# Reciprocal square roots by a power on GpSimd, and one GpSimd accumulator for the softmax sums of an attention of 16 heads

### What does this kernel compute?

```python
def layernorm(x, g, b):                      # layer 0, before the queries and before the feed-forward; EPS = 1e-5
    mu = jnp.mean(x, axis=-1, keepdims=True)
    var = jnp.var(x, axis=-1, keepdims=True)
    return (x - mu) * jax.lax.rsqrt(var + EPS) * g + b
def rms_norm(x, w):                          # five times in layers 1 to 3; EPS = 1e-6
    var = jnp.mean(x * x, axis=-1, keepdims=True)
    return w * (x * jax.lax.rsqrt(var + EPS))
# layer 0
qn = layernorm(x, ln_q_g, ln_q_b)
q = qn @ Wq * scale
k, v = jnp.split(media @ Wkv, 2, axis=-1)    # 1601 rows of context
sim = jnp.einsum('bhid,bhjd->bhij', q, k)
sim = jnp.where(media_mask[:, None, None, :], sim, neg_inf)
attn = jax.nn.softmax(sim, axis=-1)
out = jnp.einsum('bhij,bhjd->bhid', attn, v)
x = x + jnp.tanh(attn_gate) * (out @ Wo)
h = layernorm(x, ln_ff_g, ln_ff_b)
x = x + jnp.tanh(ff_gate) * (jax.nn.gelu(h @ W1, approximate=False) @ W2)
```

### Which lines change?

The power: VectorE still computes mean and variance, writes variance plus epsilon to `rs[:, 0]` and raises a semaphore; GpSimd raises it to the power in `rs[:, 1]`, which is set to -0.5 once, into `rs[:, 2]`, and VectorE waits for that. GpSimd's program has the seven powers at fixed places between its other work; the first stands ahead of the fill of the key rows at the start of a batch. In the RMS norms the square of the mean is added by one instruction for each of two row tiles.

The sums: GpSimd adds all 13 tiles of a pair in one accumulator, VectorE none, and TensorE's sum over the partitions takes one matmul for each head instead of two. ScalarE waits only for GpSimd before it writes a slot again. `normalise` waits for its own last product before it writes `rec` again.

```diff
-ADD_DVE = (5, 7, 9, 11)
-ADD_POOL = tuple(kt for kt in range(KT) if kt not in ADD_DVE)
 FF = 1024
 NEG = -1e30
+EPS = (1e-5, 1e-5, 1e-6, 1e-6, 1e-6, 1e-6, 1e-6)
 CONSTS = 9
...
             with pool.Fori(0, B) as b:
+                def rsqrt(n):
+
+                    pool.wait_ge(var_ready.handle, var_ready.at(b, n + 1))
+                    pool.sem_inc(passed.handle, 1)
+                    pool.tensor_tensor(rs[:, 2], rs[:, 0], rs[:, 1], ALU.pow).then_inc(rstd_ready.handle, 1)
+                    pool.wait_ge(rstd_ready.handle, rstd_ready.at(b, n + 1))
+                    pool.sem_inc(passed.handle, 1)
+
+                rsqrt(0)
                 pool.wait_ge(batch_ready.handle, batch_ready.at(b))
...
                     i = b * PAIRS + p
-                    for n, kt in enumerate(ADD_POOL[1:]):
+                    for n, kt in enumerate(range(1, KT)):
                         pool.wait_ge(p_exp.handle, p_exp.at(i, kt + 1))
...
+                rsqrt(1)
                 pool.wait_ge(wo_mm.handle, wo_mm.at(b))
...
                     pool.tensor_tensor(knl[:, c], knf[:, c], r32(knh[:, c]), ALU.subtract).then_inc(kn_low.handle, 1)
+                for n in (2, 3):
+                    rsqrt(n)
                 pool.wait_ge(gate_mm.handle, gate_mm.at(b * 2))
...
                     pool.memset(r32(qb2[k][:]), 0.0).then_inc(qb_init.handle, 1)
+                for n in (4, 5, 6):
+                    rsqrt(n)
...
                             act.wait_ge(add_pool.handle, add_pool.at(i, 0))
-                            act.wait_ge(add_dve.handle, add_dve.at(i, 0))
                         else:
                             act.wait_ge(pv_mm.handle, pv_mm.at(i, kt - 3))
-                            if kt - 4 in ADD_DVE:
-                                act.wait_ge(add_dve.handle, add_dve.at(i, summed(kt - 4)))
-                            else:
-                                act.wait_ge(add_pool.handle, add_pool.at(i, summed(kt - 4)))
+                            act.wait_ge(add_pool.handle, add_pool.at(i, summed(kt - 4)))
                         act.activation(prob[:, kt % 4], ST[kt % 2][:], ACT.Exp, scale=HD0 ** -0.5).then_inc(p_exp.handle, 1)
...
                     pe.wait_ge(add_pool.handle, add_pool.at(i))
-                    pe.wait_ge(add_dve.handle, add_dve.at(i))
                     for h in range(2):
-                        for k in range(2):
-                            m = mm(PV[64 * h:64 * h + 64, NT:2 * NT], ones[:, 0:64], acc[:, k, h * NT:(h + 1) * NT], k == 0, k == 1)
+                        m = mm(PV[64 * h:64 * h + 64, NT:2 * NT], ones[:, 0:64], acc[:, 0, h * NT:(h + 1) * NT])
                     m.then_inc(sum_mm.handle, 1)
...
             clink(tt(wckl[:], wck[:], r32(wckh[:]), ALU.subtract))
+            clink(dve.memset(rs[:, 1], -0.5))
             clink(dve.tensor_copy(posf[:], posi[:]))
...
-                def rstd(x, eps, rms):
-
-                    v, half, y, w = rs[:, 0], rs[:, 1], rs[:, 2], rs[:, 3]
+                def rstd(x, rms, n):
+
                     for t in range(TT):
...
                     if rms:
-                        link(tt(v, mv[:, :, 0], mv[:, :, 0], ALU.mult))
-                        link(dve.scalar_tensor_tensor(v, v, eps, mv[:, :, 1], ALU.add, ALU.add))
-                    else:
-                        link(ts(v, mv[:, :, 1], eps, None, ALU.add, ALU.bypass))
-                    dve.tensor_scalar(half, v, -0.5, None, ALU.mult)
-                    link(dve.tensor_scalar(w.bitcast(I32), v.bitcast(I32), 1, None, ALU.logical_shift_right))
-                    link(dve.tensor_scalar(y.bitcast(I32), w.bitcast(I32), -1.0, 1597463007.0, ALU.mult, ALU.add))
-                    for _ in range(3):
-                        link(tt(w, y, y, ALU.mult))
-                        link(tt(w, w, half, ALU.mult))
-                        link(dve.scalar_tensor_tensor(y, w, 1.5, y, ALU.add, ALU.mult))
+                        for t in range(TT):
+                            m = dve.tensor_scalar(mv[:, t, 1:2], mv[:, t, 0:1], mv[:, t, 0:1], mv[:, t, 1:2], ALU.mult, ALU.add)
+                        link(m)
+                    ts(rs[:, 0], mv[:, :, 1], EPS[n], None, ALU.add, ALU.bypass).then_inc(var_ready.handle, 1)
+                    dve.wait_ge(rstd_ready.handle, rstd_ready.at(b, n + 1))
...
                     dve.wait_ge(sum_mm.handle, sum_mm.at(i))
+                    if p:
+                        dve.wait_ge(norm.handle, norm.at(i - 1))
                     dve.reciprocal(rec[:], PV[:, NT:2 * NT]).then_inc(recip.handle, 1)
...
-                    def add(kt):
-                        n = ADD_DVE.index(kt)
-                        dve.wait_ge(p_exp.handle, p_exp.at(i, kt + 1))
-                        if n == 1:
-                            dve.wait_ge(sum_mm.handle, sum_mm.at(i, 0))
-                            tt(acc[:, 1], prob[:, ADD_DVE[0] % 4], prob[:, kt % 4], ALU.add).then_inc(add_dve.handle, 1)
-                        else:
-                            dve.wait_ge(add_dve.handle, add_dve.at(i, n - 1))
-                            tt(acc[:, 1], acc[:, 1], prob[:, kt % 4], ALU.add).then_inc(add_dve.handle, 1)
-
                     if p:
...
                         max_part(i + 1, 1)
-                    add(7)
                     if more:
                         max_part(i + 1, 3)
-                    add(9)
                     if more:
                         split_low(p + 2)
-                    add(11)
                     if more:
...
```

More of the change, by code:

```diff
@@ L291, in program @@
         krows_ready = sig("krows_ready")
-        chain = sig("dve_chain", 158)
+        chain = sig("dve_chain", 74)
+        var_ready, rstd_ready = sig("var_ready", len(EPS)), sig("rstd_ready", len(EPS))
         x_in, xt_mm, xt_read = sig("x_in", 7), sig("xt_mm", 7), sig("xt_read", 7)
@@ L301, in program @@
         st_mm, p_exp, pv_mm = sig("st_mm", KT), sig("p_exp", KT, primed=True), sig("pv_mm", KT, primed=True)
-        add_pool, add_dve = sig("add_pool", len(ADD_POOL) - 1, primed=True), sig("add_dve", len(ADD_DVE) - 1, primed=True)
+        add_pool = sig("add_pool", KT - 1, primed=True)
         pv_out, sum_mm, recip, norm = sig("pv_out", primed=True), sig("sum_mm", primed=True), sig("recip", primed=True), sig("norm")
@@ L349, in summed @@
         def summed(kt):
-            return max(1, ADD_DVE.index(kt)) if kt in ADD_DVE else max(1, ADD_POOL.index(kt))
+            return max(1, kt)
         def half_bank(k):
@@ L1286, in _ @@
         def _(dve):
-            prime(dve, add_dve, q_lo, max_read, recip, m1_read, qk_read, ms_read, ss_set, cn_read, done)
+            prime(dve, q_lo, max_read, recip, m1_read, qk_read, ms_read, ss_set, cn_read, done)
             count = [0]
@@ L1329, in _, with normed @@
                 turn[0] = b
-                def normed(x, eps, rms, k):
-                    rstd(x, eps, rms)
+                def normed(x, rms, k, n):
+                    rstd(x, rms, n)
                     for t in range(TT):
@@ L1370, in _ @@
                 dve.memset(mrow[96:97, S2:SK], NEG).then_inc(batch_ready.handle, 1)
-                normed(x0, 1e-5, False, 0)
+                normed(x0, False, 0, 0)
                 dve.wait_ge(xt_mm.handle, xt_mm.at(b, 1))
@@ L1506, in _ @@
                                               x0[:].rearrange("p t d -> p (t d)"), ALU.mult, ALU.add))
-                normed(xb, 1e-5, False, 1)
+                normed(xb, False, 1, 1)
                 dve.wait_ge(xt_mm.handle, xt_mm.at(b, 2))
@@ L1557, in memory_layer @@
                     link(dve.scalar_tensor_tensor(gth[:], gz[:], 0.5, xa[:], ALU.mult, ALU.add))
-                    rstd(gth, 1e-6, True)
+                    rstd(gth, True, 2 if l == 0 else 6)
                     for t in range(TT):
@@ L1580, in by_expert @@
                     return tt(xo, x, xe, ALU.subtract)
-                normed(xb, 1e-6, True, 3)
+                normed(xb, True, 3, 3)
                 link(scaled(3, W_IN))
@@ L1637, in _ @@
                 link(tt(xa[:].rearrange("p t d -> p (t d)"), X[0][:, 0:512], xb[:].rearrange("p t d -> p (t d)"), ALU.add))
-                normed(xa, 1e-6, True, 4)
+                normed(xa, True, 4, 4)
                 scaled(4, W_CROSS).then_inc(xt_read.handle, 1)
@@ L1668, in _ @@
                 link(tt(xb[:].rearrange("p t d -> p (t d)"), X[0][:, 0:512], xa[:].rearrange("p t d -> p (t d)"), ALU.add))
-                normed(xb, 1e-6, True, 5)
+                normed(xb, True, 5, 5)
                 link(scaled(5, W_POST))
```

### Where does the old version spend its time?

How to read it: one execution, slowest core, us unless ns; L and a number is a source line. 1 busy time by engine, 2 the same in 40 slices (tenths; PEclk the granted TensorE clock), 3 DMA queues, 4 the chain that set the end, 5 groups by cost and what they waited for, 6 DMA issues and landing times.

```text
span 2481.1 us, 36903 instructions
## 1 busy us (share of the span) xinstructions
PE 2054.5 (83%) x12060; PEld 1495.6 (60%) x12060; DVE 1440.0 (58%) x2443; ACT 923.9 (37%) x1714; POOL 577.1 (23%) x520
## 2 busy tenths in 40 slices
PE   3999787988499978798849997879875998787986
PEld 2766575547366657555736666755564665674555
DVE  6777345753677634574377763467437776346733
ACT  1554122551255413255125441326413554131731
POOL 2555210000265511000035551100004555010000
PEclk9999898799699989889969998978996999897998
DMA  4000201001000010100110001010011000101000
GB/s 164 12 8 9 100 1 56 23 1 40 30 10 8 37 71 1 77 1 1 40 30 10 11 35 70 1 77 1 1 40 30 10 10 35 70 1 77 1 1 5
DMA packets 17634, 74.76 MB, mean 30 GB/s; under 512 B 2321, under 2 KB 9745, under 8 KB 13969
## 3 DMA queue, kind: packets, MB, share of 16 engines
q1 hardware_dynamic: 16272, 68.51, 7.5%
q10 hardware_dynamic: 1152, 3.67, 0.4%
HBM read 71.12 MB, written 1.05 MB: 29 GB/s over the span
## 4 chain that ended last, share of the span: by engine, by line
PE 63%; DVE 21%; issue 10%; ACT 5%; DMA 1%; DVEq 0%; SPq 0%; POOL 0%; ACTq 0%; POOLq 0%
PE x L744 25%; PE pv L744 17%; PE st L744 13%; PE mi L744 6%; DVE max_parts L1418 4%; DVE rstd_work L1301 1%; DVE prob_sums L1626 1%; ACT k_hi_lo L542 1%; DVE k_hi_lo L1301 1%; PE x L765 1%; DVE q_lo_shift L1427 1%; ACT probs L578 1%; DVE rstd_work L1362 1%; DVE max_cross L1651 1%; DVE bn_stats L1345 1%
## 5 line engine op out<-in xcount | busy, mean ns | idle before, releaser
L578 ACT ACTIVATE probs<-st 128x512 f32<-128x512 f32 x416 | 228.6, 596 | 346.7 <-PE st L744 344.9
L487 POOL TENSOR_TENSOR prob_sums<-prob_sums,probs 128x512 f32<-128x512 f32 x224 | 288.1, 1286 | 221.4 <-ACT probs L578 202.6
L1651 DVE TENSOR_REDUCE max_cross<-x 128x1 f32<-128x512 f32 x384 | 238.7, 682 | 73.5 <-PE x L744 71.3
L1418 DVE TENSOR_REDUCE max_parts<-x 128x1 f32<-128x832 f32 x256 | 248.7, 1014 | 15.1 <-PE x L744 13.4
L744 PE MATMUL st<-q_hi_hi,k_hi_lo 128*128 128x256 f32 x832 | 232.1, 310 | 14.8 <-DVE q_lo_shift L1427 14.8
L744 PE MATMUL pv<-probs,v 128*64 128x256 f32 x1664 | 230.9, 396 | 3.7 <-DVE recip_sum L1433 3.7
L744 PEld LDWEIGHTS st<-q_hi_hi,k_hi_lo 128*128 128x128 f32 x832 | 160.0, 192 | 93.5 <-issue 85.8
L744 PE MATMUL st<-q_lo_shift,k_hi_rows 128*128 128x256 f32 x832 | 210.9, 285 | 0.0
L444 POOL TENSOR_SCALAR k_hi_rows<-probs,const_cols 64x1664 fp32r<-64x1664 f32 x16 | 26.4, 1661 | 756.6 <-DVE probs L1370 756.3
L744 PE MATMUL x<-ck_stack,cq_blocks 128*128 128x512 f32 (+1 forms) x512 | 194.6, 446 | 2.6 <-DVE max_cross L1651 0.6
L744 PE MATMUL x<-k_hi_rows,q_hi 128*128 128x416 f32 x512 | 147.1, 385 | 28.6 <-DVE max_parts L1418 13.6
(11 more groups left out here) (278 smaller groups left out, 4333.7 us busy)
## 6 DMA issues: line engine op xcount, KB each, us to landing
w_gate_up<-in_wgu SPq DMA_DIRECT2D x4, 3072.0 KB, 10.1
w_ff<-in_w SPq DMA_DIRECT2D x8, 1024.0 KB, 6.7
w_qk<-in_wqk SPq DMA_DIRECT2D x4, 2048.0 KB, 8.9
w_pair<-in_w SPq DMA_DIRECT2D x32, 192.0 KB, 2.3
w_down<-in_wdn SPq DMA_DIRECT2D x4, 1536.0 KB, 13.4
w_dense<-in_wd SPq DMA_DIRECT2D x4, 1024.0 KB, 12.0
mask_ints<-in_mask SPq DMA_DIRECT2D x4, 832.0 KB, 4.4
ctx_t_raw<-in_ctxT SPq DMA_DIRECT2D x4, 832.0 KB, 6.3
```

The costliest lines, as they stand in the source:

```text
L487: pool.tensor_tensor(acc[:, 0], acc[:, 0], prob[:, kt % 4], ALU.add).then_inc(add_pool.handle, 1)
L578: act.activation(prob[:, kt % 4], ST[kt % 2][:], ACT.Exp, scale=HD0 ** -0.5).then_inc(p_exp.handle, 1)
L1418: dve.tensor_reduce(mxs[:, qt, h, half:half + 1], X[n % 2][:].rearrange("p (c n) -> p c n", c=2)[:, :, 0:QUART], AX.XY, ALU.max).then_inc( ...
L1651: t = dve.tensor_reduce(mxc[:, qt, h, c:c + 1], bank, AX.X, ALU.max)
```

### What were the times without the change?

| | |
|---|---|
| Time, median of 3 runs (lowest, highest) | 2481.84 us (2481.72, 2484.37) |
| The profiled execution: its time, its span | 2482.91 us, 2481.1 us |
| Busy in the span: TensorE, VectorE, ScalarE, GpSimd | 2054.5, 1440.0, 923.9, 577.1 us |
| Chain that ended last, by engine | TensorE 63%, VectorE 21%, issue 10%, ScalarE 5%, DMA 1% |
| Mean granted clock of TensorE | 0.9 of full speed |

### What was expected?

TensorE was taken to bound the first attention, with the normalisations on the path while it idles or warms up. 2482 us less 27 (pairs) and 41 (normalisations) gave 2414 us, range 2386 to 2446.

### What happened to the run time?

The edit saved 2.6% of the run time.

| | before | changed |
|---|---|---|
| Time, median (lowest to highest), us | 2482.48 (2481.72 to 2484.37) | 2418.67 (2411.62 to 2422.48) |
| Ratio to before, 95% interval | | 0.9739, 0.9715 to 0.9762 |
| The profiled execution: its time, its span, us | 2482.91, 2481.1 | 2419.39, 2417.6 |
| Busy: TensorE, VectorE, ScalarE, GpSimd, us | 2054.5, 1440.0, 923.9, 577.1 | 2026.3, 1302.0, 922.8, 775.8 |

The changed kernel is 63.8 us faster, 2.6%. Its page: busy time, share of the span and instructions of each engine (PE is TensorE, PEld its weight load, DVE VectorE, ACT ScalarE, POOL GpSimd), the chain that ended last by engine, and two groups of GpSimd's instructions (count, busy us, mean ns of one, idle before them).

A forecast was written before the change was run, and what follows sets the result against it.

The forecast's parts named there:

- 41 was forecast: Seven normalisations with the power on GpSimd: 12 us a batch less, 48 in four, less 7 for other engines: 41 us.
- 27 was forecast: First attention, all additions on GpSimd and halved matmuls over the sums: 0.85 us less per pair, 27 us for 32 pairs.
- The matmuls over the sums are halved, 0.55 us a pair: First attention: the change halves TensorE's matmuls over the sums, 1.09 us per pair on the path, so 0.55 us less.
- VectorE's additions leave the way of the maxima, 0.85 us a pair with the matmuls: First attention: three additions leave VectorE, whose maxima TensorE awaits (0.29 us once); with the halved matmuls 0.85 us per pair.
- GpSimd's four more additions bring no new wait: First attention: GpSimd's work grows from 14.93 to 20.1 us per pair; one 1.29 us addition fits TensorE's 2.0 us per tile.
- The power with its two semaphores takes 0.75 us, and four of the seven normalisations (the second, fifth, sixth and seventh) gain 1.5 to 2 us each: Normalisations: 0.75 us, estimated without a measured power, replaces Newton's 2.24 us; these four places gain 1.5 to 2 us each.
- The second of them gains 1.5 to 2 us: Second normalisation: one of four places expected to gain 1.5 to 2 us each from the power on GpSimd.
- The third and fourth normalisation gain 1.3 us a batch together: Third and fourth normalisation: only 1.3 us together, since TensorE has other work to finish there.
- The first normalisation gains 4.5 us, since the fill must wait: First normalisation: GpSimd's key-row fill waits behind the power, so steps of 5.61 and 2.31 us run before it: 4.5 less.
- 7 us were taken off for what other engines then end last: Normalisations: 7 us subtracted from the 48 us gained in four batches, for what other engines then end last.
- The rival: a power that takes 5 us each time, and a kernel of 2521 us: Normalisations: slow software power, 5 us with semaphores; 28 lose 2.8 us each, 78 us; kernel 2521 us; chance of slower 0.06.

### Why was the prediction right in its sum and wrong in four of its terms?

The time was forecast at 2414 us, between 2386 and 2446, and measured at 2418.67. The main cause of the gain of 63.8 us is the power on GpSimd, with what it moved in GpSimd's program: with the power alone, and the sums split as before, the kernel took 2441.3 us, 41.4 less, where 41 was forecast. Half of that, 20.9 us, lies in the first normalisation, and 14.7 us of it come from the order: GpSimd's fill of the key rows, which ran beside the chain of small instructions, now waits for it. With the sums alone the kernel took 2462.75 us, 20.0 less, where 27 was forecast: its trace has 28.2 us gained between the shifts and 7.9 lost in the last pairs.

That 41.4 us met 41 is in part luck. Two of the terms below were too large by some 9 and 5 us in four batches. Some 6 us behind the fifth normalisation and 3 us more than forecast at the first came in their place, and 7 us had been taken off beforehand.

- **The matmuls over the sums are halved, 0.55 us a pair.** Right in kind. With those matmuls doubled again a pair took 25.02 us instead of 24.58, so it is 0.44: eight of them take 1.09 us, but four take 0.65 and not half.
- **VectorE's additions leave the way of the maxima, 0.85 us a pair with the matmuls.** Too small: the seven intervals from one write of the shifts to the next in a batch gained 29.0 us in four batches, 1.04 each. The matmuls over the sums stand in 24 of these 28 and make 10.6 us; the other 18.4 us, 0.66 each, are put down to VectorE's additions by subtraction; they were not run by themselves, and the granted clock of some pairs is in it. The first of them (tiles 5 and 7) had stood between two maxima and took 1.46 us.
- **GpSimd's four more additions bring no new wait.** Wrong, and this is the step that failed in the sums. It compared 1.29 us for an addition with 2.0 us, the mean time of a key tile in a pair that prepares another one. The last pair of a batch prepares none: there TensorE takes two tiles in 2.16 us, 1.08 each, GpSimd adds one in 1.35, and TensorE waited 2.98 us for the sums instead of 0.82. With the last pair alone split again between GpSimd and VectorE the wait was 0.87 us and the kernel took 2411.96 us, 6.7 less, of which the trace shows 5 us at that place at like granted clocks. GPSIMD Engine Reference, section 4.1 (Engine selection), of the Trainium skill puts an elementwise operation of two inputs at about twice VectorE's time on GpSimd. The trace agrees: 1.29 us against 0.68 for an addition of 128x512 that nothing disturbed.
- **The power with its two semaphores takes 0.75 us, and four of the seven normalisations (the second, fifth, sixth and seventh) gain 1.5 to 2 us each.** The instruction takes 0.69 and the whole way 0.90, and the new form of the variance costs 0.3 more, so the way from statistics to scaling in an RMS norm fell from 3.82 to 2.76 us, 1.06. That is a third less than the lower end. The seventh gained just this. The fifth and sixth gained 1.5 and 1.4 us up to the use of their transposes, so the forecast was met there for a reason that it did not have: TensorE transposed at its higher clock, in 0.66 us instead of 1.11 behind the fifth. Behind that, the cross-attention gained 5.9 us in four batches, which no term had (below).
- **The second of them gains 1.5 to 2 us.** Wrong. It gained 2.7 us up to the scaling and lost 2.8 in it, since the memset of `v_cross` now waits behind the power on GpSimd and starts together with the scaling: 3.54 us instead of 0.73. With the memset moved behind the scaling it took 0.74 us and the kernel 2406.48 us, 12.2 less. A wait moved ahead of other work in an engine's program also moves that work, and the forecast looked for this only where it helped.
- **The third and fourth normalisation gain 1.3 us a batch together.** They gained 0.15: the preparation of the cross keys by TensorE and ScalarE ends last there, and it ends when it did. In the changed kernel TensorE stands idle for 1.18 us before its transposes, for ScalarE's last write of the cross keys.
- **The first normalisation gains 4.5 us, since the fill must wait.** Right, though not all of it: 5.2 us from statistics to scaling, but the scaling itself, which was to be free of the fill too, still lasts 2.13 us beside it in three of the four batches (2.31 before). The kernel before, with only the fill moved behind the normalisation and Newton's steps kept, took 2468.56 us, 14.2 less. So the order, not the power, makes 14.7 of the 20.9 us there, and the shorter chain 6.3.
- **7 us were taken off for what other engines then end last.** A lump without a place; the losses were at the second, third and fourth normalisation.
- **The rival: a power that takes 5 us each time, and a kernel of 2521 us.** It did not come: the whole way takes 0.90 to 0.99 us in all 28 places of the trace.

The Trainium skill has the rule behind two of these points in SBUF — State Buffer, section "Who interferes with whom": GpSimd and VectorE share a pair of ports, and whichever of them issues first keeps the other out for its whole instruction if VectorE's one runs in a mode with two ports, or reads two inputs from SBUF while GpSimd's reads SBUF too. The trace agrees where the scaling of 128x256 twice lasted 3.54 us beside a memset of 3.18 us, where the halving of two numbers per partition before Newton's first step lasted 1.60 us beside the fill (0.17 without), and where reductions of 128x832 from PSUM took 1.01 to 1.02 us whether GpSimd worked beside them or not.

### What carries over to other kernels?

When an instruction moves to another engine's program, list what stood around it there: what is now held back until it is done, and what is released by it at the moment when the first engine goes on. Compare an engine's load with its neighbours' pace stage by stage, above all in the last turn of a pipeline, where the preparation of the next turn no longer slows them. A chain of tiny dependent instructions is worth what the engines around it wait, and an order that keeps a long instruction of GpSimd off it can be worth more than shortening it: 14.7 us against 6.3 at the first normalisation here.

### What did the runs show of the hardware?

- GpSimd raises 128x2 numbers to a power in 0.69 us (687 to 703 ns in 28 instructions), and starts 0.18 us after VectorE's instruction has ended (0.27 us at the first normalisation of a batch); VectorE goes on 0.03 to 0.04 us behind the power.
- After a shorter wait TensorE's clock stayed up in several places, and this was not forecast. Behind the fifth normalisation TensorE had stood idle for 2.48 us before and ran its transposes and the next matmuls at the lower of its two levels (1.2 GHz: granted clock 0.50 from 429.8 to 431.9 us). In the changed kernel it had stood for 1.46 us, was granted 1.00 (2.4 GHz), and the same instructions took little more than half. With the memset of `v_cross` moved behind the scaling of the second normalisation the transposes there took 0.65 us after 1.26 us of idle time, where they took 1.12 after 4.04. That the shorter wait is the cause is not shown: no run changed the idle time alone, and in the fourth batch of the changed kernel the same transposes took 0.66 us at 1.00 after the same 4.04 us (the last row below). The feed-forward and layer 1 behind them then took 56.4 us at 0.82, where the other three batches took 53.6 to 54.2 us at 0.89 to 0.90. Before, then changed, then the fourth batch of the changed kernel:

```profile
429.78 1.11 PE L765 MATMUL x<-const_f,x_normed 128*128 128x128 f32 x4 [2.48 <-DVE x_normed L1336]
...
431.87 2.08 PE L744 MATMUL mi<-x_t,w_cq 128*128 128x256 f32 x4 [0.97 <-DVE x_t L1573]
```

```profile
414.66 0.66 PE L775 MATMUL x<-const_f,x_normed 128*128 128x128 f32 x4 [1.46 <-DVE x_normed L1345]
...
416.29 1.13 PE L754 MATMUL mi<-x_t,w_cq 128*128 128x256 f32 x4 [0.97 <-DVE x_t L1564]
```

```profile
2066.26 0.66 PE L775 MATMUL x<-const_f,x_normed 128*128 128x128 f32 x4 [4.04 <-DVE x_normed L1347]
```

- The seventh pair of a batch, in which TensorE waits once for 2.1 us for VectorE's part of the keys, took 25.44 us in batch 0 at a granted clock of 0.93 and 26.84 us in batch 1 at 0.87, with the same work. The changed kernel's times spread over 11 us where the kernel before's spread over 3; stretches like these can be the reason, which no run here shows.
